# First layers of a four-layer image kernel: updates of the image gathered into one write, through products of weights

**Trace summary.** The page is one execution under the profiler, slowest core; times in us unless marked ns, Lnnn a source line. Parts: engine busy times, 40 slices in busy tenths (PEclk is TensorE's granted clock), DMA queues, the critical chain, the costliest instruction groups (busy, mean ns, idle before and its releaser), DMA issues.

```text
span 1989.0 us, 37180 instructions
## 1 busy us (share of the span) xinstructions
PE 1756.6 (88%) x15128; PEld 798.8 (40%) x15128; DVE 1430.6 (72%) x2219; ACT 787.3 (40%) x1546; POOL 1358.9 (68%) x581
## 2 busy tenths in 40 slices
PE   5887776769999999999999999999999668898884
PEld 2332322424434434434444444444343345555541
DVE  5676677787787777777777777777874138888776
ACT  0441221014555545545554545545456223333320
POOL 0583230007978888887869879788888329899896
PEclk8898989869999999999999999999999879999997
DMA  5000003012000100101001001001001021222121
GB/s 182 1 2 0 1 1 124 0 49 106 23 2 2 65 2 23 44 1 65 2 1 65 1 2 65 2 2 65 2 2 44 11 100 30 71 92 91 50 72 45
DMA packets 48160, 75.08 MB, mean 38 GB/s; under 512 B 30532, under 2 KB 30838, under 8 KB 47990
## 3 DMA queue, kind: packets, MB, share of 16 engines
q1 hardware_dynamic: 38486, 72.11, 10.3%
q10 hardware_dynamic: 9504, 0.59, 0.3%
HBM read 44.83 MB, written 25.17 MB: 35 GB/s over the span
## 4 chain that ended last, share of the span: by engine, by line
PE 77%; DVE 13%; issue 4%; ACT 2%; DMA 2%; POOL 1%; SPq 0%; POOLq 0%; DVEq 0%; ACTq 0%
PE AV L645 13%; DVE MX L1261 6%; PE S L619 6%; PE RB L864 6%; PE S L681 3%; PE S L596 3%; PE AV L877 3%; PE RB L619 3%; PE RB L913 2%; PE S L631 2%; PE S L753 2%; PE S L623 2%; PE RB L596 2%; PE RB L681 2%; PE S L671 2%
## 5 line engine op out<-in xcount | busy, mean ns | idle before, releaser
L1170 POOL TENSOR_TENSOR ACC<-ACC,PR 128x1024 f32<-128x1024 f32 x360 | 841.9, 2382 | 69.2 <-ACT PR L1003 69.2
L1003 ACT ACTIVATE PR<-S 128x512 f32<-128x512 f32 x673 | 361.5, 603 | 371.1 <-PE S L631 253.7
L1261 DVE TENSOR_REDUCE MX<-S 128x1 f32<-128x512 f32 x648 | 411.2, 683 | 122.9 <-PE RB L596 55.3
L1170 POOL TENSOR_TENSOR ACC<-PR 128x1024 f32<-128x1024 f32 x72 | 169.0, 2369 | 370.2 <-ACT PR L1003 145.0
L645 PE MATMUL AV<-PR,VT 128*32 128x512 f32 x2304 | 313.4, 617 | 3.0 <-ACT PR L1003 2.5
L1261 DVE TENSOR_REDUCE MX<-RB 128x1 f32<-128x512 f32 x335 | 218.1, 683 | 75.5 <-PE S L596 60.6
L1003 ACT ACTIVATE PR<-RB 128x512 f32<-128x512 f32 x321 | 179.9, 604 | 191.2 <-PE SUM L631 81.9
L619 PE MATMUL S<-HI 32*128 32x512 f32 x673 | 193.8, 492 | 6.2 <-DVE NMR L1274 3.1
L1196 POOL TENSOR_TENSOR PR<-WO,WRK 128x1792 f32<-128x1792 f32 x32 | 155.9, 4895 | 24.3 <-issue 10.5
L1196 POOL TENSOR_TENSOR PR<-WO,VT 128x1792 f32<-128x1792 f32 x32 | 154.9, 4869 | 14.8 <-DMA WO<-WO 13.4
L596 PE MATMUL S<-HI 32*128 32x512 f32 x648 | 158.2, 509 | 6.0 <-ACT PR L1003 3.3
(11 more groups left out here) (325 smaller groups left out, 3354.5 us busy)
## 6 DMA issues: line engine op xcount, KB each, us to landing
X<-out_y SPq DMA_DIRECT2D x24, 1024.0 KB, 5.0
out_y<-X SPq DMA_DIRECT2D x16, 1024.0 KB, 4.8
X<-in_x SPq DMA_DIRECT2D x8, 1024.0 KB, 8.8
OHU<-out_y SPq DMA_DIRECT2D x8, 512.0 KB, 4.2
X<-out_y SPq DMA_DIRECT2D x8, 512.0 KB, 4.3
out_y<-X SPq DMA_DIRECT2D x8, 512.0 KB, 3.1
out_y<-OHU SPq DMA_DIRECT2D x8, 512.0 KB, 3.1
WO<-WO SPq DMA_DIRECT2D x128, 16.0 KB, 1.8
```

The source lines that it names most:

```text
L1003: nc.scalar.activation(exps(s, pair)[:, HALF * one:HALF * one + HALF], RING[ring.place()], ACT.Exp, scale=1.0 if i is None else float(D) * ...
L1170: nc.gpsimd.tensor_tensor(ACC[:, pair, :], so_far, exps(s, pair), ALU.add).then_inc(pool_used, 1)
L1261: nc.vector.tensor_reduce(out=MX[:, h, t, keys:keys + 1], in_=bank(), op=ALU.max, axis=AX.X).then_inc(ring_free, 1)
```

**Timings so far.**

| what | value |
|---|---|
| time, median of 3 | 1995.8 us (1995.02 to 1996.72) |
| the profiled execution | 1990.84 us, span 1989.0 us |
| TensorE matmul (PE) busy | 1756.6 us, 88% |
| VectorE (DVE) busy | 1430.6 us, 72% |
| ScalarE (ACT) busy | 787.3 us, 40% |
| GpSimd (POOL) busy | 1358.9 us, 68% |
| mean granted TensorE clock | 0.944 of full speed |

**Task.**

```python
def _L0_conv_ref(feature_map, concepts, w_theta, w_phi, w_g, w_o, gamma_sa, gamma_moca):
    th, ph, g = (conv1x1(feature_map, w) for w in (w_theta, w_phi, w_g))    # 32 channels each
    lat = casual_attention(th, ph, g).reshape(B, L, H, W)
    sa_out = gamma_sa * conv1x1(lat, w_o) + feature_map
    enc = conv1x1(sa_out, w_theta)
    lat2 = casual_attention(enc, phi_c, phi_c).reshape(B, L, H, W)          # 128 concepts
    return gamma_moca * conv1x1(lat2, w_o) + sa_out

def _L1_conv_ref(x, conv_w, conv_b, lin1_w, lin2_w, gamma):
    out_map = jnp.einsum('bchw,kc->bkhw', x, conv_w) + conv_b[None, :, None, None]   # 10 classes
    prob = out_map / norm_wgt[None, :, None, None] / norm_map[:, None, :, :]
    ratio = sigmoid(relu(prob.mean(axis=(2, 3)) @ lin1_w.T) @ lin2_w.T)
    out = jnp.einsum('bkhw,kc,bk->bchw', prob, wgt, ratio)
    return gamma[0] * out + x
```

**Patch.**

- The four add stages are gone. X is not updated between the layers. Where a later stage needs w_theta or the class weights times the updated image, it takes them times the old X and adds a 32x32 (or 32-wide) product of weights times the latent. These products (GG) are made once, in a new job "weights" at the end of the start.
- gamma_sa is applied when GG is copied, gamma_moca when the second latent is copied out; a second re-read adds the two latents into one (LAT).
- "write" now adds both the latent through w_o (WOT) and the class part (CWR) into the same bank, and VectorE adds the bank to X once. A write stage serves four images for one half of the channels and one half of the pixels. Its products have 32 rows each: one for each image, at that image's own rows of the array.
- The gated class weights are one tensor (CWR) instead of four masked ones (CW4).
- For group 0, AFTER and the writes are hung on steps 3 to 15 of window 1; behind the window only its last values, the sums and the spread of their inverse are left. The fillers in group 1's list are distributed anew.

```diff
-AFTER = [("reread", 0), ("add", 0, 0), ("encode", 0), ("concepts", 0), ("add", 0, 1), ("softmax", 0),
-         ("encode", 1), ("turn", 0), ("mix", 0), ("concepts", 1), ("softmax", 1), ("turn", 1), ("mix", 1)]
-AFTER += [("reread", 1), ("add", 1, 0), ("add", 1, 1), ("classes",), ("norms",), ("pool",), ("hidden",),
-          ("gates",), ("regate",)] + [("write", _j) for _j in range(H)]
-
-
-
-START = [("v", 0)] + maxima(0)[:4] + [("v", 1)] + maxima(0)[4:] + [("negate", 0), ("flip", 0)]
+AFTER = [("reread", 0), ("encode", 0), ("concepts", 0), ("softmax", 0), ("encode", 1), ("turn", 0), ("mix", 0),
+         ("concepts", 1), ("softmax", 1), ("turn", 1), ("mix", 1), ("reread", 1), ("classes",), ("norms",),
+         ("pool",), ("hidden",), ("gates",), ("regate",)]
+WRITES = [("write", _n) for _n in range(2 * CT)]
+AFTER_AT = (3, 3, 4, 4, 5, 5, 6, 6, 7, 7, 8, 8, 9, 9, 10, 10, 11, 11, 12, 13, 14, 15)
+
+
+
+START = [("v", 0)] + maxima(0)[:4] + [("v", 1)] + maxima(0)[4:] + [("negate", 0), ("flip", 0), ("weights",)]
...
-    for n, stage in enumerate(AFTER[:-H]):
-        jobs[3 + n // 2].append(stage)
+    for step, stage in zip(AFTER_AT, AFTER + WRITES):
+        jobs[step].append(stage)
...
-            ("add", 1, 0): [("qk",) + job for job in QK_ORDER],
-            ("add", 1, 1): [("v", n) for n in range(4)]}
-    for stage, n in ((("classes",), 2), (("norms",), 2), (("pool",), 1), (("hidden",), 1), (("gates",), 1),
-                     (("regate",), 1)):
+            ("reread", 1): [("qk",) + job for job in QK_ORDER[:2]],
+            ("classes",): [("qk",) + job for job in QK_ORDER[2:]],
+            ("norms",): [("v", n) for n in range(4)]}
+    for stage, n in ((("pool",), 3), (("hidden",), 2), (("gates",), 2), (("regate",), 1)):
...
+        WOT = WO[:, 0, :]
+        WON = sb("WON", [P, CT, D])
+        GG = sb("GG", [P, 2, D])
...
-        PRB = LAT
-        CW4 = [LATC[g].rearrange("p (j c) -> p j c", j=H) for g in range(2)]
+        LAT2 = NRM
+        PRB = SQ
+        CWR = [LATC[g][:, 0:C] for g in range(2)]
...
             def after(g, stage):
                 what, half = stage[0], stage[-1]
-                if what == "add":
-
-                    src = LAT[g]
-                    if stage[1] == 0 or half == 0:
-                        all_read()
+                if what == "encode":
+
+                    all_read()
+                    dst = bank()
+                    cols = slice(HALF * half, HALF * half + HALF)
+                    for t in range(CT):
+                        for j in range(H):
+                            mm(dst[D * j:D * j + D, :], WL0[:, t, 0:D], X[:, H * g + j, t, cols],
+                               start=(t == 0), stop=False)
                     if half == 0:
                         pe.wait_ge(pe_ready, pe_need.add())
                     for j in range(H):
-                        for t in range(CT):
-                            mm(bank(), WO[:, j, P * t:P * t + P], src[:, HALF * half:HALF * half + HALF],
-                               start=True, stop=True).then_inc(ring_full, 1)
-                elif what == "encode":
-                    all_read()
-                    qk_l0(g, 0, half)
+                        row = slice(D * j, D * j + D)
+                        last = mm(dst[row, :], GG[row, 0, :], LAT[g][row, cols], start=False, stop=True)
+                    last.then_inc(ring_full, 1)
...
-                                last = mm(dst[D * j:D * j + D, :], CWT[:, t, :], X[:, H * g + j, t, cols],
-                                          start=(t == 0), stop=(t == CT - 1))
+                                mm(dst[D * j:D * j + D, :], CWT[:, t, :], X[:, H * g + j, t, cols],
+                                   start=(t == 0), stop=False)
+                        if part == 0:
+                            pe.wait_ge(pe_ready, pe_need.add())
+                        for j in range(H):
+                            row = slice(D * j, D * j + D)
+                            last = mm(dst[row, :], GG[row, 1, :], LAT[g][row, cols], start=False, stop=True)
...
+                    t, part = stage[1] // 2, stage[1] % 2
+                    cols = slice(HALF * part, HALF * part + HALF)
+                    if stage[1] == 0:
                         pe.wait_ge(pe_ready, pe_need.add())
+                    dst = [bank() for _ in range(H)]
+                    for j in range(H):
+                        row = slice(D * j, D * j + D)
+                        mm(dst[j], WOT[row, P * t:P * t + P], LAT[g][row, cols], start=True, stop=False,
+                           skip_group_check=True)
+                    for j in range(H):
+                        row = slice(D * j, D * j + D)
+                        mm(dst[j], CWR[g][row, P * t:P * t + P], PRB[g][row, cols], start=False, stop=True,
+                           skip_group_check=True).then_inc(ring_full, 1)
+
+            def weights():
+
+                pe.wait_ge(w_scaled, 1)
+                dst = bank()
+                for part, w in enumerate((WL0, CWT)):
                     for t in range(CT):
-                        for part in range(2):
-                            mm(bank(), CW4[g][:, j, P * t:P * t + P],
-                               PRB[g][:, HALF * part:HALF * part + HALF],
-                               start=True, stop=True).then_inc(ring_full, 1)
+                        for j in range(H):
+                            last = mm(dst[D * j:D * j + D, D * part:D * part + D], WON[:, t, :], w[:, t, 0:D],
+                                      start=(t == 0), stop=(t == CT - 1))
+                last.then_inc(ring_full, 1)
...
-            for stage in AFTER[-H:]:
-                after(0, stage)
             spread(3)
             between = first_jobs()
-            for stage in AFTER:
+            for stage in AFTER + WRITES:
...
-                    reread(LAT[g], LATC[g])
-                elif what == "add":
-                    for j in range(H):
-                        for t in range(CT):
-                            xs = X[:, H * g + j, t, HALF * half:HALF * half + HALF]
-                            nc.vector.scalar_tensor_tensor(out=xs, in0=bank(),
-                                                           scalar=GAM[:, stage[1]:stage[1] + 1], in1=xs,
-                                                           op0=ALU.mult, op1=ALU.add).then_inc(ring_free, 1)
+                        reread(LAT[g], LATC[g])
+                    else:
+                        reread(LAT2[g], LATC[g])
+                        link(nc.vector.scalar_tensor_tensor(out=LAT[g], in0=LAT[g], scalar=GAM[:, 0:1], in1=LAT2[g],
+                                                            op0=ALU.mult, op1=ALU.add))
+                    dve.sem_inc(pe_ready, 1)
...
-                    nc.vector.tensor_copy(LATC[g][:, HALF * half:HALF * half + HALF],
-                                          bank()).then_inc(ring_free, 1)
+                    nc.vector.tensor_scalar(LATC[g][:, HALF * half:HALF * half + HALF], bank(), GAM[:, 1:2], None,
+                                            ALU.mult).then_inc(ring_free, 1)
                 elif what == "classes":
                     for part in range(2):
                         cols = slice(HALF * part, HALF * part + HALF)
-                        nc.vector.tensor_scalar(OM[g][:, cols], bank(), CB[:, :], None,
-                                                ALU.add).then_inc(ring_free, 1)
-                        own()
-                        link(nc.vector.tensor_tensor(SQ[g][:, cols], OM[g][:, cols], OM[g][:, cols], ALU.mult))
+                        src = bank()
+                        link(nc.vector.tensor_scalar(OM[g][:, cols], src, CB[:, :], None, ALU.add))
+                        nc.vector.scalar_tensor_tensor(out=SQ[g][:, cols], in0=src, scalar=CB[:, :],
+                                                       in1=OM[g][:, cols], op0=ALU.add,
+                                                       op1=ALU.mult).then_inc(ring_free, 1)
+                    own()
...
-                    for j in range(H):
-                        last = nc.vector.tensor_scalar(CW4[g][:, j, :], CW[:, :], RG[:, :], BMASK[:, j:j + 1],
-                                                       ALU.mult, ALU.mult)
-                    link(last)
+                    link(nc.vector.tensor_scalar(CWR[g], CW[:, :], RG[:, :], None, ALU.mult))
...
-                    j = stage[1]
-                    for t in range(CT):
-                        for part in range(2):
-                            xs = X[:, H * g + j, t, HALF * part:HALF * part + HALF]
-                            nc.vector.tensor_tensor(xs, bank(), xs, ALU.add).then_inc(ring_free, 1)
-                    if j == H - 1:
+                    t, part = stage[1] // 2, stage[1] % 2
+                    for j in range(H):
+                        xs = X[:, H * g + j, t, HALF * part:HALF * part + HALF]
```

(51 more changed lines are left out.)

**Predicted.** Between 145 and 440 us a serial list of stages passing between TensorE and VectorE was taken as the bound, neither engine full. Terms: -64 - 8 - 5 + 8 + 5 + 5 = -59, rounded to -61, giving 1935 us, range 1918 to 1953.

**Outcome.** Run time went down by 2.7%.

The changed kernel takes 1941.66 us (median of 4, 1940.41 to 1943.17) against 1996.26 us before (1995.02 to 1998.31): 54.6 us less. The ratio is 0.9726, with a 95% interval from 0.9709 to 0.9743. The forecast was 1935 us.

The account below looks back on a forecast made before the run.

Parts of the forecast that it names:

- the deleted add stages: Between 145 and 440 us: four add stages a group leave the serial list, 64 us less for both groups.
- uncovered exponentials: Both groups: waits for ScalarE's exponential that an add stage had covered appear, 2 to 3 us each, 5 us in the sum.
- 5 us for the clock: Same stretches: an emptier TensorE is granted less clock, costing perhaps 5 us.
- the price of the adds in the second group's list: Group 1's list: 32 full products removed, 32 us at clock 0.85, with VectorE's 24 us of additions running under them.
- what the writes leave behind when they move into the window: Gap behind window 1: group 0's writes leave its 15 us; sums and the inverse's round trip stay, about 5 us.
- the writes' products overlap: Write stages: row-tiled products of four images overlap, so a group's writes take TensorE 7 us instead of 14.
- The rival: 32-row products do not overlap, 27 us a group instead of 7, plus 14 us more per group: 2003 us; slower given 0.02.
- the gated weights: Masked class weight copies, 5.5 us once a group: one copy is left, saving 4 us each, 8 in all.
- what was added: Each group: three small products of 0.9 us and the addition of the latents, 1.5 us; 8 us more in both.
- The move of the writes: Group 0's writes go inside window 1, adding 7 us there and shortening the gap behind it; net gain 3 us.
- fewer hand-overs: Serial list: has fewer hand-overs as well, the reason given for rounding the sum from -59 to -61 us.

**Why the prediction was right, and what was mis-sized.**

**The cause: the deleted add stages.** The forecast put nearly the whole gain on them, 64 us for 64 full products taken off a serial list, with VectorE's additions running beneath. The kernel before with only those products and additions left out took 1940.65 us against 2000.08 on the same chip, 59.4 us less, as a ratio 0.9701; the whole change has 0.9726. That is the main cause of the measured 54.6 us, shown by itself. In the two kernels' profiles the deletion is worth 51.4 us up to the first scores of the next window: 29.4 in the second attention window and 21.9 in the list of stages of the second group of images. The forecast had 32 us gross for each, and 54 us for both after 5 us for uncovered exponentials and 5 us for the clock.

**The step that was too high: the price of the adds in the second group's list.** By the forecast's net sum 27 us were due there, and 21.9 came. The adds had covered other waits. Without them ScalarE's exponential (1.92 us) and GpSimd's group norm factors and apply (from 317.4 to 321.4 us) stand on the chain, and the emptier TensorE is granted less clock, 0.70 instead of 0.83 in that stretch. The forecast had named the exponential and 5 us for the clock, but not the group norm. How the shortfall divides between them was not separated. When, in the changed kernel, the next window's query and key products were moved behind the class products, the wait for the group norm went away in the profile (5.1 us within the list), though 1.8 us were lost again in writes at half clock, and the timed runs (1936 to 1950 us) were too far apart to decide it.

**The step that failed: what the writes leave behind when they move into the window.** The forecast said that the gap behind the second window would fall from 15 us to about 5, the sums and the round trip of their inverse. It stayed at 16.9 us. The writes' move lets the four 1 MB stores of the first group start at 259.69 us, just ahead of the 8 KB transfer that the round trip begins with (260.51 us), and that transfer then took 10.23 us. With the stores held back until the round trip was over, it took 1.84 us, the gap 8.6 us, and the kernel 1933.09 us, a ratio of 0.9665 (0.9647 to 0.9683) against the change's 0.9726; up to the first scores of the next window, where the profiles can be laid side by side, 6.4 us are gained by it. Before the change the same transfer was issued at 284.5 us, with the stores only at 297.8 us behind it. So the mechanism that the forecast had for the gap, a bare round trip, is right without the stores, though it takes 8.6 us and not 5, a figure that rested on no row: the sums take 1.8 us, the two transfers 1.8 each and the spread's product 2.1, and small steps lie between them. The new neighbour on the DMA engines was what the forecast missed.

The Trainium skill, DMA: Bandwidth & Descriptors, section "Issuing engines are not separate DMA queues", says that transfers issued by different engines run on the same 16 DMA engines and interleave. The trace agrees: the transfer was issued by ScalarE and the stores by SyncE, and it was the stores that drew it out, to 10.23 us from 1.84. The same page of the Trainium skill, section "Queues, rings and completion order", says that each DMA engine goes round the queues that have work for it packet by packet. The trace shows such a mixture from 264 us on, but a thin one. Queue 1 carries the stores, queue 10 the small transfer, here in the changed kernel from 264 to 266 us and from 266 to 268 us (packets, MB, share of 16 engines):

```profile
q1 hardware_dynamic: 210, 0.80, 101.9%
q10 hardware_dynamic: 26, 0.00, 0.9%
...
q1 hardware_dynamic: 194, 0.79, 99.6%
q10 hardware_dynamic: 48, 0.00, 1.6%
```

From 262 to 264 us no packet of queue 10 is recorded at all, 1.5 to 3.5 us after its issue. Why the small queue waits that long, and is served no oftener then, stays open.

**Right: the writes' products overlap.** Four images' 32-row products take 0.86 to 1.14 us together, where one full product takes 0.86, so a write stage's eight take 2.0 us at full clock. The rival, by which they would run one after another and the time come to 2003 us, is out. The Trainium skill, TensorEngine Tiling (Array Packing), section "Theoretical Speedup", gives up to four times for a dimension of 32; the trace agrees (3.43 us for four full products, 0.86 to 1.14 for four of 32 rows). It bought little: in the second group's list the four write stages take 14.2 us instead of 15.5, since VectorE's 16 additions of 0.68 us and the hand-overs bind them. The forecast of 2 us for that was near the 1.4.

**Right, with a smaller size: the gated weights.** The forecast had 5.5 us once a group for the four masked copies, 8 us saved in all. Its row ended at 420 us and held only the first group's four; the second group's, at 422.7 us, took 1.39 us together. One copy takes 0.35 us. By the durations 6.2 us were saved.

**Too low: what was added.** The forecast had three small products of 0.9 us and an addition of latents of 1.5 us in each group, 8 us in all. There are four small products in a group, two ahead of the second attention and two for the classes. They take 1.0 to 1.9 us each and the addition 1.3 us, 12.5 us in both groups by the durations; how much of that stands on the chain was not separated.

**The move of the writes.** The forecast had a net gain of 3 us. With the writes put back behind the window, the kernel took 1934.22 us (ratio 0.9675, 0.9658 to 0.9692), so as the change makes it the move is a loss, 6.1 us up to the first scores of the next window. The writes inside the window delay its last values by 8.2 us, where 7 were forecast, and its last sums by 4.2. With the stores held back, the place in the window ends the gap 3.3 us earlier than the place behind it (266.7 against 270.0 us). But the two kernels reach the next window at 383.9 and 384.2 us, and their times, 1933.09 and 1934.22, cannot be told apart by their intervals.

**The sum.** The forecast was 61 us, 54.6 were measured. Besides the 54 us net for the adds it had 7 us for all the rest, 2 of them added at the end for fewer hand-overs, from no row. In the profiles the rest brings nothing: up to the first scores of the next window the changed kernel is 1.9 us behind the one that only lacks the adds. Its second window is 6.3 us longer, its gap 0.3 us longer and its list 4.7 us shorter. With the stores held back as well, it is 4.5 us ahead.

**What to carry to other kernels.**

Here work on a serial list of hand-overs was worth most of its duration, 51.4 of 65.2 us of products, though both engines were a quarter idle; take off the waits that it covered, and look for them one by one (here an activation and a group norm on another engine). When an instruction moves earlier, ask what it releases: a finished tile lets its stores go, and megabytes of stores ahead of a transfer of a few kilobytes on the critical path can cost nearly the whole length of the stores, here 8.3 us. Here such stores were better held until the small transfers had landed.

**What had not been expected of the hardware.**

- A transfer of 8 KB took 10.23 us beside 4 MB of stores from another issuing engine, and 1.84 us without them, though its packets do mix with theirs.
- Time won in one place was lost again through TensorE's clock in another. After the empty gap of the changed kernel the clock granted from 264 to 280 us was 0.50, that is 1.2 GHz instead of 2.4. Of the 8.3 us won in the gap by holding the stores back, 2 were lost again up to the next window: one stretch of the list ran at 0.50 there and at 1.00 in the changed kernel. Of 5.1 us won by putting the class products first, 1.8 were lost in writes at half clock, though the 29 us before them were no emptier (13.0 against 12.9 us busy). The Trainium skill, TensorE: Matmul & The Clock Gate, section "Part 1: The HAM clock gate", says that the clock which the gate lets through depends on how busy the engine has been recently; this trace agrees, with 0.50 after an idle stretch and 1.00 from 240 to 260 us, when TensorE was busy for 18.2 of 20 us.
- With the writes taken out of it, the second window ended on GpSimd: eight additions of 2.4 us on end held its last sums, so that these came only 4.2 us earlier and the last values 8.2.
